# One queue of transfers in a mixture-of-experts loop: rows to add to ahead of W2's right half, token copies ahead of all sums

## The chip, the cores and the metric

The kernel runs on all 8 cores of one Trainium2 chip. Each core computes 2048 of the 16384 tokens on its own; there is no traffic between cores. The metric is the device time of the slowest core in microseconds (us).

## The reference

One layer with two parts, on x of shape (2, 8192, 2048), float32:

```
x = layernorm(x + attn(x)); x = layernorm(x + ffn(x))
attn: q = x Wq^T; v = x Wv^T; ret_t = lam * ret_(t-1) + v_t per head (16 heads of 128)
      out = layernorm(q * ret) * silu(x Wg^T); return out Wo^T
ffn:  rw = sigmoid(x Wg^T) over 8 experts; the 2 best, weights normed to sum 1
      per expert e: (silu(x W1[e]^T) * (x W3[e]^T) * weight) W2[e]^T, summed over the two
```

W1 and W3 are 1024 x 2048 per expert, W2 is 2048 x 1024. All weights arrive as float32 and are cast to bf16 on their way into SBUF by DMAs that POOL (GpSimd) issues.

## The kernel before

The first part, up to about 1090 us of the profiled execution, computes attention, the first layernorm and the router. For each expert its tokens are sorted into blocks of 256 slots by tables in HBM (`tabH`, written by `records`, read by `slots`). Then come NS = 23 **steps**, one block of 256 token slots of one expert each. Experts have two or three blocks, one expert behind the other; seven times the expert changes.

A step s has two phases on PE. In the **hidden** phase (`hidden`, line 1334) eight chunks `weS[0..7]` (W1 and W3 for 128 of the 1024 inner features each) are multiplied with the 256 tokens, which lie transposed in `xTS`; ScalarE takes the silu, VectorE multiplies (`gate`, line 1071) into `gTS`. In the **down** phase (`down`, line 1352) `gTS` is multiplied with W2 in eight sums r = 0 to 7 of 8 matmuls each: r = 0 to 3 give the left half of the 2048 outputs from chunks `weS[8]` and `weS[9]`, r = 4 to 7 the right half from `weS[10]` and `weS[11]`. The sums rotate through four PSUM banks, so sum r + 4 waits until VectorE has added sum r (`add_y`, line 1086) to the gathered rows in `accS`. Between the sums PE transposes the next step's tokens (`turn_x`, line 1318, four blocks a step, one PSUM bank), and VectorE copies each block to `xTS` (`copy_xt`, line 1066).

**Transfers.** `weight(s, c)` (line 504) reads chunk c of step s, 1 MiB in SBUF, 2 MiB of float32 in HBM. Where step s has the expert of s - 1, its indices are out of bounds and no byte moves, but the request passes through the queue. Chunks 5, 6 and 7 (`AHEAD`) go a step earlier to three buffers `stageS` (`weight_ahead`, line 498), from where VectorE copies them with `put` (line 1077). `tokens(s)` gathers token rows (line 537). `rows(s)` (line 550) gathers into `accS` the rows that step s adds to: x after the first layernorm, or, for a token's second expert, what its first expert's step wrote. It waits until step s - 1's sums are written to `rowsH` (`d_pw`; SP writes them, line 408), and until the finished rows of step s - 2 have landed in the output (`d_so`, since they leave from the same `accS` buffer). `finished(s, sub)` (line 559) scatters finished rows, and waits for the scatter before it to land.

All these but SP's writes are issued by POOL, one after the other in program order, into one queue (q0), which the 16 DMA engines serve in that order. POOL waits in `next_weight(c)` until step s has done with chunk c (`h_pe` for c < 8, `y_pe` for W2), then asks for the chunk of step s + 1. VectorE too works in program order, so an instruction that waits for a transfer holds up all behind it.

**The order before**, in POOL's step s: `slots(s + 4)`; chunks 0, 1, 2, 3; `rows(s)`; chunk 4; staged 5; tokens of s + 2; `finished(s - 1, 0)`; staged 6 and 7; chunks 8, 9 (behind the fourth sum); `finished(s - 1, 1)`; chunks 10, 11 (behind the eighth sum). VectorE's down phase is copy 0, sums 0 and 1, copy 1, sums 2 and 3, and so on; PE's has one transposed block ahead of sums 0, 2, 4 and 6. In step 0, VectorE has the `put` of step 1's three staged chunks behind gates 5, 6 and 7; they have the expert of step 0 here. Chunk 4 of step 0 is asked for before the last two `records`, chunks 5 to 7 behind the first `slots` and `tokens`, W2's four chunks behind `rows(0)` and `tokens(1)`.

## Time and profile before

| | us |
|---|---|
| median of 3 runs | 2288.88 |
| lowest and highest | 2282.86, 2404.32 |
| the profiled execution | 2277.76 |
| its span, slowest core (core 3) | 2276.2 |
| the other cores' spans | 2247.0 to 2272.6 |
| PE busy | 2010.5 (88%) |
| VectorE, ScalarE, POOL busy | 844.3, 539.8, 599.8 |
| packets of q0, share of 16 engines' span | 58.5% |

The span runs from the first to the last instruction of a core; the profiled execution's own time is 1.6 us longer. All rows below are of core 3. A line of a window gives its bounds, its length, the busy time and number of instructions of PE, PEld (weight loads), DVE (VectorE), ACT (ScalarE) and POOL, the granted share of TensorE's clock (1.00 is 2.4 GHz, 0.50 is 1.2 GHz), the mean busy share of the 16 DMA engines (packets overlap at the edges, so it can pass 1), and GB/s. A timeline's line has the start, the duration, the engine, the line of the kernel, the operation, what it writes and reads, and the engine's idle time before it with what ended it.

### The profile page before, as it was taken

Reading aid. Unit: us, or ns where it says so; the run is one execution under the profiler, and the core shown is the slowest. Engines: PE = TensorE matmul, PEld = TensorE weight load, DVE = VectorE, ACT = ScalarE, POOL = GpSimd, SP = SyncE. Lnnn points to the kernel's source line nnn. Section 1 sums busy time; section 2 is a strip of 40 time slices with the busy share of each in tenths; the row PEclk is TensorE's granted clock in tenths of the full one; section 3 lists DMA queues with packets and bytes.
Section 4 is the critical chain, followed back from the end, with each engine's and each line's share of the span. In section 5 each row is a group of like instructions: output and inputs, shape, how many; then the busy total and the mean of one; then the engine's idle time right before and its main releaser. Section 6 shows DMA issues by size and latency. Waiting matters only on the chain.

```text
span 2276.2 us, 35347 instructions; the slowest of 8 cores (2247.0 to 2276.2 us)
## 1 busy us (share of the span) xinstructions
PE 2010.5 (88%) x13326; PEld 1219.2 (54%) x13326; DVE 844.3 (37%) x2229; ACT 539.8 (24%) x689; POOL 599.8 (26%) x665
## 2 busy tenths in 40 slices
PE   4789999999999879996559898998989989797995
PEld 2234444444444334443537676776667766565673
DVE  0000053265468635655323343333433333232331
ACT  1111110011021124343013222332223322222233
POOL 2111100000000101111524443453435435243320
PEclk9899999999999989998779999999999999899998
DMA  9999734334432894444658959699597899959832
GB/s 152 151 169 169 129 66 73 67 65 73 69 54 38 143 217 163 159 162 124 147 112 185 198 151 197 172 200 204 158 200 181 194 204 208 227 170 206 203 149 82
DMA packets 98614, 340.99 MB, mean 150 GB/s; under 512 B 44176, under 2 KB 44176, under 8 KB 70032
## 3 DMA queue, kind: packets, MB, share of 16 engines
q0 software_dynamic: 84144, 247.91, 58.5%
q1 hardware_dynamic: 14304, 90.81, 10.8%
q8 instruction: 110, 1.80, 0.3%
q14 instruction: 56, 0.46, 0.1%
HBM read 827.62 MB, written 122.29 MB: 417 GB/s over the span
## 4 chain that ended last, share of the span: by engine, by line
PE 58%; DMA 25%; DVE 6%; issue 5%; ACT 4%; POOL 2%; another core or an unknown queue 0%; DVEq 0%; ACTq 0%; POOLq 0%
PE ps L1160 27%; PE ps L1334 17%; DMA outtm<-accS,recU 11%; PE ps L1352 9%; DMA accS<-rowsH,srcU 6%; DMA xring<-xpre 3%; DMA stageS<-wxT,widU 2%; PE ps L1259 1%; ACT xbS L685 1%; DVE xsS L924 1%; PE ps L1318 1%; DMA woS<-woT 1%; ACT L688 1%; DVE xbS L951 1%; ACT L696 1%
## 5 line engine op out<-in xcount | busy, mean ns | idle before, releaser
L1160 PE MATMUL ps<-xT,wring 128*128 128x512 bf16 x3072 | 686.8, 382 | 24.1 <-DMA wring<-wqT 15.1
L1334 PE MATMUL ps<-xTS,weS 128*128 128x256 bf16 x5888 | 648.2, 273 | 1.1 <-DVE xTS L1066 1.1
L1334 PEld LDWEIGHTS ps<-xTS,weS 128*128 128x128 bf16 x5888 | 576.8, 98 | 73.5 <-issue 1.3
L1160 PEld LDWEIGHTS ps<-xT,wring 128*128 128x128 bf16 x3072 | 296.8, 98 | 388.8 <-issue 46.6
L1352 PE MATMUL ps<-weS,gTS 128*128 128x512 bf16 x1472 | 352.1, 395 | 27.3 <-DVE gTS L1071 27.3
L504 POOL DMA_INDIRECT weS<-wxT,widU x198 | 198.0, 1000 | 298.1 <-PE ps L1352 115.6
L1352 PEld LDWEIGHTS ps<-weS,gTS 128*128 128x128 bf16 x1472 | 145.9, 102 | 194.9 <-issue 53.8
L1259 PE MATMUL ps<-woS,yS 128*128 128x512 bf16 x1024 | 229.7, 383 | 18.3 <-DMA woS<-woT 17.2
L1071 DVE TENSOR_TENSOR gTS<-silS,ps 128x256 bf16<-128x256 f32 x184 | 77.4, 421 | 446.6 <-ACT silS L704 444.6
L1086 DVE SCALAR_TENSOR_TENSOR accS<-ps,recS,accS 128x512 f32<-128x512 f32 x184 | 135.8, 749 | 247.6 <-DMA accS<-rowsH,srcU 127.6
L730 ACT ACTIVATE sqJ<-accS 128x2048 bf16<-128x2048 f32 x46 | 87.9, 1910 | 463.0 <-DVE accS L1086 463.0
L1259 PEld LDWEIGHTS ps<-woS,yS 128*128 128x128 bf16 x1024 | 98.7, 98 | 136.0 <-issue 24.4
L1318 PE MATMUL ps<-identb,xgS 128*128 128x128 bf16 x736 | 61.4, 232 | 108.1 <-DVE xTS L1066 87.6
L704 ACT ACTIVATE silS<-ps 128x256 f32<-128x256 f32 x184 | 70.7, 384 | 323.0 <-PE ps L1334 322.8
L1318 PEld LDWEIGHTS ps<-identb,xgS 128*128 128x128 bf16 x736 | 52.1, 104 | 127.5 <-issue 114.4
L666 ACT ACTIVATE sqS<-yS 128x512 bf16<-128x512 bf16 x64 | 40.3, 630 | 325.3 <-DVE yS L838 325.3
L498 POOL DMA_INDIRECT stageS<-wxT,widU x66 | 80.6, 1222 | 102.9 <-DVE weS L1077 88.0
L1077 DVE COPY weS<-stageS 128x4096 bf16<-128x4096 bf16 x69 | 87.8, 1273 | 41.5 <-DMA stageS<-wxT,widU 31.7
L518 POOL DMA_INDIRECT tabH<-recT,ridU x32 | 31.2, 976 | 268.5 <-DVE recT L911 253.2
L559 POOL DMA_INDIRECT outtm<-accS,recU x46 | 46.3, 1006 | 208.5 <-DMA outtm<-accS,recU 134.2
L763 DVE COPY ZS<-ps 16x512 f32<-16x512 f32 x4 | 2.7, 687 | 253.3 <-PE ps L1168 253.2
L716 ACT ACTIVATE accS<-accS,fnb,frs 128x2048 f32<-128x2048 f32 x46 | 95.8, 2085 | 0.7 <-DVE fnb L1114 0.7
(196 smaller groups left out, 1287.5 us busy)
## 6 DMA issues: line engine op xcount, KB each, us to landing
rowsH<-accS SPq DMA_DIRECT2D x46, 1024.0 KB, 14.3
xring<-xpre POOLq DMA_DIRECT2D x48, 512.0 KB, 8.8
wring<-wvT POOLq DMA_DIRECT2D x32, 512.0 KB, 5.3
xsS<-xtm SPq DMA_DIRECT2D x16, 1024.0 KB, 5.7
rowsH<-xsS SPq DMA_DIRECT2D x16, 1024.0 KB, 6.1
wring<-wqT POOLq DMA_DIRECT2D x24, 512.0 KB, 6.1
weS<-wxT POOLq DMA_DIRECT2D x9, 1024.0 KB, 32.2
xT<-xfm POOLq DMA_DIRECT2D x16, 512.0 KB, 34.8
```

Source lines behind the costliest of these rows:

```text
L498: po.indirect_dma_start(out=stageS[i][:], out_offset=None, in_=wx_d, in_offset=bass.IndirectOffsetOnAxis(one(widU, s * NCH + AHEAD[i]), 0) ...
L504: po.indirect_dma_start(out=weS[c][:], out_offset=None, in_=wx_d, in_offset=bass.IndirectOffsetOnAxis(one(widU, s * NCH + c), 0), bounds_c ...
L716: ac.activation(out=a, in_=a, func=AF.Identity, bias=one(fnb, q), scale=one(frs, q)).then_inc(of_act, 1)
L730: ac.activation(out=sqJ[:], in_=accS[2 * (s % 2) + sub][:], func=AF.Square, accum_out=one(fsq, 2 * s + sub)).then_inc(fq_act, 1)
L1071: dv.tensor_tensor(out=gTS[:, col(m % FT, SLOT)], in0=silS[m % 3][:], in1=ps[HB[m % 3]][:, SLOT:2 * SLOT], op=ALU.mult).then_inc(gg_ok, 1)
L1077: dv.tensor_copy(out=weS[AHEAD[i]][:], in_=stageS[i][:]).then_inc(m_ok, 1)
L1086: dv.scalar_tensor_tensor(out=a, in0=ps[YB[r % 4]][:], scalar=one(recS, 4 * q + 3), in1=a, op0=ALU.mult, op1=ALU.add, accum_out=one(fsm, 4 ...
L1160: mm = pe.matmul(out=ps[bank][:], lhsT=ring[n % NWR][:, kt * P:(kt + 1) * P], rhs=xk(c, kt), start=(kt == 0), stop=(kt == KT - 1))
L1259: mm = pe.matmul(out=ps[2 * (j % 2) + c][:], lhsT=ytok(kt, i), rhs=woS[kt][:, col(2 * pr + c)], start=(kt == 0), stop=(kt == KT - 1))
L1318: mm = pe.transpose(out=psb[bank][:, k * P:(k + 1) * P], in_=xgS[2 * (s % 2) + sub][:, kt * P:(kt + 1) * P], identity=identb[:])
L1334: mm = pe.matmul(out=ps[HB[m % 3]][:, w * SLOT:(w + 1) * SLOT], lhsT=weS[ft][:, o:o + P], rhs=xTS[:, col(kt, SLOT)], start=(kt == 0), stop ...
L1352: mm = pe.matmul(out=ps[YB[r % 4]][:], lhsT=gTS[:, o:o + P], rhs=weS[FT + NYC * nn + k][:, col(2 * q + c)], start=(ft == 0), stop=(ft == F ...
```

## The change

Five edits, all in the expert stage:

1. POOL: `rows(s)` moves ahead of chunks 2 and 3, behind chunks 0 and 1.
2. POOL: chunks 10 and 11 of step s are no longer asked for at the end of step s - 1, but in step s, behind `rows(s)` and ahead of chunks 2 and 3 of step s + 1.
3. PE and VectorE: the next tokens' four blocks are transposed ahead of sums 0, 1, 2 and 3, and VectorE copies all four before it adds any sum.
4. VectorE: the copies of step 1's staged chunks move from behind gates 5, 6 and 7 of step 0 to behind step 0's additions.
5. POOL: chunk 4 of step 0 is asked for together with chunks 5 to 7 instead of before the last two `records`.

```diff
-        early = NEAR + 1
         for t in range(NTOK - 2):
             records(t)
-        po.wait_ge(o_pe, 2 * NTOK)
-        for c in range(NEAR, early):
-            weight0(c)
         records(NTOK - 2)
...
-        for c in range(early, FT):
+        for c in range(NEAR, FT):
             weight0(c)
...
                     if c < FT:
                         po.wait_ge(h_pe, FT * s + c + 1)
                     else:
-                        po.wait_ge(y_pe, 8 * s + (4 if c < FT + NYC else 8))
+                        po.wait_ge(y_pe, 8 * s + 4)
                     weight(s + 1, c)
...
             next_weight(0)
             next_weight(1)
+            if s:
+                rows(s)
+
+                for c in (10, 11):
+                    po.wait_ge(y_pe, 8 * s)
+                    weight(s, c)
             next_weight(2)
             next_weight(3)
-            if s:
-                rows(s)
-            else:
+            if s == 0:
                 for i in range(3):
                     weight_ahead(1, i)
             next_weight(4)
...
             if s:
                 finished(s - 1, 1)
-            next_weight(10)
-            next_weight(11)
...
-                if more and ft in AHEAD:
+                if s and more and ft in AHEAD:
                     put(dv, s + 1, AHEAD.index(ft))
+
+            for n in range(4):
+                if more:
+                    copy_xt(dv, 4 * s + 4 + n)
             for r in range(8):
-                if more and r % 2 == 0:
-                    copy_xt(dv, 4 * s + 4 + r // 2)
                 add_y(dv, s, r)
+            if s == 0:
+                for i in range(3):
+                    put(dv, 1, i)
...
             for r in range(8):
-                if s + 1 < NS and r % 2 == 0:
-                    turn_x(pe, 4 * s + 4 + r // 2)
+                if s + 1 < NS and r < 4:
+                    turn_x(pe, 4 * s + 4 + r)
                 down(pe, s, r)
```

## Rows read from the trace of the kernel before

**Rows 1.** The page: the chain that ended last, by engine (share of the span).
```profile
PE 58%; DMA 25%; DVE 6%; issue 5%; ACT 4%; POOL 2%; another core or an unknown queue 0%; DVEq 0%; ACTq 0%; POOLq 0%
```

**Rows 2.** The list of waits, 1300 to 2276 us: total us, times, longest.
```profile
DVE accS L1086 <- DMA accS<-rowsH,srcU: 116.7, 21, 16.6
```

**Rows 3.** Windows of the loading steps: us, busy by engine, PEclk, DMA share, GB/s.
```profile
1508.23:1563.83 55.60, 46.50 (x353) 34.04 (x352) 17.11 (x46) 13.82 (x17) 20.13 (x19) 0.91 1.01 201
...
sum 392.56, PE 321.09 PEld 236.91 DVE 119.53 ACT 96.69 POOL 143.66; mean PE 45.87 PEld 33.84 DVE 17.08 ACT 13.81 POOL 20.52
```

**Rows 4.** The same of the steps behind them.
```profile
1563.83:1607.72 43.89, 43.71 (x354) 33.04 (x353) 17.17 (x46) 13.81 (x17) 22.49 (x21) 1.00 0.85 203
...
1851.75:1902.09 50.34, 46.17 (x353) 33.89 (x352) 17.16 (x46) 13.81 (x17) 22.01 (x20) 0.93 1.02 219
...
2114.12:2165.28 51.16, 45.83 (x354) 33.88 (x353) 16.99 (x46) 13.81 (x17) 20.77 (x19) 0.93 0.83 198
sum 328.47, PE 312.21 PEld 233.74 DVE 119.86 ACT 96.68 POOL 152.27; mean PE 44.60 PEld 33.39 DVE 17.12 ACT 13.81 POOL 21.75
```

**Rows 5.** The same of the seven single steps.
```profile
1182.97:1226.52 43.55, 43.55 (x354) 33.09 (x352) 17.27 (x46) 13.81 (x17) 21.14 (x20) 1.00 0.63 149
...
sum 304.82, PE 304.82 PEld 231.74 DVE 119.73 ACT 96.69 POOL 139.83; mean PE 43.55 PEld 33.11 DVE 17.10 ACT 13.81 POOL 19.98
```

**Rows 6.** POOL, steps 8, 9: start, us, line, operation [idle before <-releaser].
```profile
1516.15 0.99 POOL L504 DMA_INDIRECT weS<-wxT,widU  x1 [0.91 <-PE ps L1334]
...
1524.39 0.99 POOL L550 DMA_INDIRECT accS<-rowsH,srcU  x1 [0.27 <-issue]
...
1564.06 1.01 POOL L559 DMA_INDIRECT outtm<-accS,recU  x1 [15.87 <-PE ps L1352]
1565.34 1.01 POOL L504 DMA_INDIRECT weS<-wxT,widU  x1 [0.27 <-issue]
...
1583.42 0.99 POOL L550 DMA_INDIRECT accS<-rowsH,srcU  x1 [3.70 <-DMA outtm<-accS,recU]
```

**Rows 7.** Timeline of VectorE, step 0: the copies of staged chunks.
```profile
1116.48 1.23 DVE L1077 COPY weS<-stageS 128x4096 bf16<-128x4096 bf16 x1 [0.50 <-DMA stageS<-wxT]
...
1122.45 1.23 DVE L1077 COPY weS<-stageS 128x4096 bf16<-128x4096 bf16 x1 [4.25 <-DMA stageS<-wxT]
...
1129.03 1.23 DVE L1077 COPY weS<-stageS 128x4096 bf16<-128x4096 bf16 x1 [5.02 <-DMA stageS<-wxT]
...
1164.07 1.23 DVE L1077 COPY weS<-stageS 128x4096 bf16<-128x4096 bf16 x1 [31.70 <-DMA stageS<-wxT,widU]
```

**Rows 8.** POOL's requests for `accS` rows in step 4, by tile.
```profile
DMA to landing us min/median/max: 5.7/6.8/7.9
```

**Rows 9.** Timeline of PE in step 15, behind its wait.
```profile
1892.63 5.72 PE L1352 MATMUL ps<-weS,gTS 128*128 128x512 bf16 x16
```

**Rows 10.** A window of the same stretch, columns as in rows 3.
```profile
1893.00:1897.00 4.00, 4.00 (x11) 1.42 (x10) 2.18 (x6) 0.00 (x0) 0.00 (x0) 0.51 1.00 236
```

**Rows 11.** Timeline of POOL, steps 15 and 20: the first request for rows.
```profile
1873.53 1.65 POOL L550 DMA_INDIRECT accS<-rowsH,srcU  x1 [5.90 <-DMA outtm<-accS,recU]
...
2138.65 0.99 POOL L550 DMA_INDIRECT accS<-rowsH,srcU  x1 [8.64 <-DMA outtm<-accS,recU]
```

**Rows 12.** Timeline of VectorE, step 9: the first addition to the second rows.
```profile
1600.22 0.75 DVE L1086 SCALAR_TENSOR_TENSOR accS<-ps,recS,accS 128x512 f32<-128x512 f32 x1 [0.45 <-DMA accS<-rowsH,srcU]
```

**Rows 13.** Timeline of PE, step 13: the first two sums.
```profile
1780.88 3.62 PE L1352 MATMUL ps<-weS,gTS 128*128 128x512 bf16 x16
```

**Rows 14.** VectorE, step 13: the last staged copy, the first token copy.
```profile
1781.58 1.43 DVE L1077 COPY weS<-stageS 128x4096 bf16<-128x4096 bf16 x1
1782.92 0.67 DVE L1066 COPY xTS<-ps 128x1024 bf16<-128x1024 bf16 x1
```

**Rows 15.** Timeline of POOL: the first `slots`.
```profile
1092.93 1.06 POOL L526 DMA_INDIRECT rec2S<-tabH,rowU  x1 [2.07 <-DMA tabH<-recT,ridU]
```

**Rows 16.** Timeline of VectorE: the row numbers that `slots` uses.
```profile
1089.78 0.18 DVE L1016 CAST rowU<-rowF 128x23 uint32<-128x23 f32 x1
```
## The prediction, made before the changed kernel was run

> **What bounds the kernel now.** Start with the chain of waits [rows 1]: PE holds 58% of it, DMA 25%. Lateness of DMA is what an edit of the queue's order can reach. Next, the list of waits in the second half [rows 2]: VectorE waits 116.7 us for rows to add to (`accS`), far more than for any other DMA. Then the expert stage cut at the first `hidden` matmul of each step. A step costs PE 43.5 us when nothing is late. Seven steps read the next expert's weights while they compute; they take 392.6 us together, and the 16 DMA engines are busy all through them (share 1.01 in step 8) [rows 3]. The seven steps behind them take 328.5 us, at shares of 0.83 to 1.02 in the three shown [rows 4]. Steps 1, 4, 7, 10, 13, 18 and 21 take 43.55 us each, with a share near 0.6 [rows 5]. So the whole loss between step 1 and the last is 392.6 + 328.5 - 14 x 43.55 = 111 us, all of it in those seven pairs. I write L for the loading step of a pair and N for the next.
>
> Inside the pair of steps 8 and 9 [rows 6], POOL asks for `weS` chunks 0 to 3 from 1516.15 on, and for the rows at 1524.39, behind all four. VectorE adds them only behind those chunks, and PE idles meanwhile. But in step 9 the rows are asked for at 1583.42, and what POOL waited for there is the landing of output rows (`d_so`), not chunk 3. That output was asked for at 1564.06, behind chunks 8 and 9 in one queue. So L loses its time to the queue's order, while N ends at a time that the DMA engines set.
>
> **Step L.** Rows stand behind two chunks instead of four. Where chunks follow each other VectorE takes one every 6.0 to 6.6 us: the copies of three staged chunks, each of which waited for its landing, start at 1116.48, 1122.45 and 1129.03 [rows 7]; I take 6.3. The rows come 12.6 us earlier. VectorE needs them only behind four copies now. The idle time of L, 392.6 - 7 x 43.55 = 88 us, nearly goes: step 8 ends near 1508.2 + 44.9 = 1553.1 instead of 1563.8. POOL holds chunks 2 and 3 back while it waits for the output of the step before, but chunks 0 and 1 are queued by then and give DMA 12.6 us of work, so that costs nothing.
>
> **Step N.** What is late next is W2's right half. Today chunks 10 and 11 are asked for at the end of L, 18 us ahead of the rows [rows 6]; after the change they stand behind the rows, which still wait for the output. Its landing does not move: the same packets stand ahead of it, and the engines are full. The queue is empty when POOL is released. Where the queue is short, two requests 1.26 us apart need 7.9 us for the second to land [rows 8], so 9.2 us from the first. Two chunks follow: 12.6 us. Then PE has half of one sum and three more: 28 matmuls, and 16 last 3.45 us (the 3.62 shown [rows 13] with the overlap to the next taken off), so 6.05 us. Behind PE's wait in step 15 the granted clock was 0.51 (1.2 GHz), and 16 matmuls took 5.72 us, 2.1 more [rows 9, 10]. PE's wait for chunk 11 is longer than that in all but the earliest pairs, so I add 2.1. N ends 9.2 + 12.6 + 8.2 = 30.0 us after the request for rows. For steps 9, 15 and 20 that is 1613.4, 1903.5 and 2168.7 [rows 6, 11]; they end now at 1607.7, 1902.1 and 2165.3 [rows 4]: +5.7, +1.4 and +3.4. Mean 3.5, times 7: +24 us. Against it stands that packets of one request reach the 16 engines at different times, so that the queue is not quite empty. **Bounds:** below, if chunk 11 lands when the last rows land now (VectorE takes them at 1600.22 [rows 12]) and the clock holds, step 9 ends 1600.2 + 6.05 = 1606.3, 1.5 us early, -10 us in all. Above, chunks of 8.0 us, that is 3.4 us more per pair, +48 us. I take +21, near the worked value and a little toward the lower bound for that overlap.
>
> A chunk is 1 MiB in SBUF read as 2 MiB of float32. The Trainium skill, page "DMA: Bandwidth & Descriptors", section Specifications, puts the limit of HBM per core near 358 GB/s, which would make a chunk 5.9 us as an estimate, just under the spacing in [rows 7]. It speaks against the change as a whole: an order moves no byte faster. By it two chunks would cost 0.9 us less per pair, 6 us less in the sum. The same page, section Anatomy of one DMA, fits a DMA from POOL with 2.0 us and bytes at 436 GB/s; for 2 MiB of rows that is 6.8 us where [rows 8] has 9.2, and would take another 17 us off. The row decides.
>
> **Rows copied ahead of all sums.** In a step without lateness PE now turns the second block of token rows behind one sum instead of two. The first sum starts at 1780.88 [rows 13]; 8 matmuls are 1.73 us, so PE is there at 1782.61. VectorE ends the first copy at 1783.59, since a copy of a staged chunk (1.43 us) stands ahead of it [rows 14]. With the handover PE idles 1.1 us. At the other end the first addition starts behind the fourth copy, near 1789.7, and ends 0.2 us after PE wants its bank. So 1.3 us per step; the bounds are 1.0 (the wait for the first copy alone) and 1.6. In the pairs DMA sets the end and hides it. Seven single steps: +9 us. VectorE's work is the same in number. PE has four sums finished when rows are late, and no token copy waits for them any more; that shortens L, and is in its 44.9.
>
> **Step 0.** Today VectorE stands at the copy for step 1's first staged chunk for 31.70 us [rows 7], with three gates of step 0 behind it, and PE waits with it. That chunk is skipped (same expert) but its landing comes in the queue's order, at 1164.0, just behind chunk 11's. The change moves these copies behind the additions; PE can then sum as W2 lands, and ends behind chunk 11. Against this, chunk 4 no longer travels while DMA is quiet, but in the full queue: +6.3 us. Its 1 MB was in flight while POOL waited for records; `slots` started at 1092.93 though the row numbers were there at 1089.96 [rows 15, 16], so up to 2.7 us come back. Chunk 11 at 1164.0 + 6.3 - 2.7 = 1167.6, and 8.2 us behind it step 1 starts at 1175.8, against 1182.97 [rows 5]: -7 us. Bounds: -15 (chunk 4 hidden wholly, clock high) and -2. POOL then stands at `weight_ahead(2, 0)` until these copies, about 10 us longer than now, with step 2's tokens behind it; these are needed some 35 us later, so nothing waits.
>
> POOL issues the same number of requests, and SP's writes of `rowsH` only start earlier within the pair. The last step has no next weights, and its end is unchanged.
>
> **Sum.** -7 (step 0) + 9 (single steps) + 21 (pairs) = +23 us. The profiled execution took 2277.8 us (span 2276.2), 11 us less than the median of the runs shown, 2288.9, whose lowest is 2282.9. 2277.8 + 23 = 2301 on the profiled execution's scale; I set the level of the runs at 2282.9, the middle of these three, which is 5 us higher: **2306 us**, some 1% above that level. A measurement tells about 2% from no change, 46 us, so this counts as within 2%.
>
> **Rivals.** *The queue never runs empty* (chance 0.25): rows and chunks merely change places in N. For it: a request's packets spread over several us. Against: [rows 8], and POOL's 1 us per request. The pairs give -10, the sum is -8: 2275 us. *The idle time really goes* (0.06): W2's right half comes in time, both steps of a pair take 44.9: 721.0 - 628.6 = -92 us, in all -90: 2192 us. For it: single steps have DMA to spare [rows 5]. Against: the share is 1.0 through L [rows 3], and N's request waits for output which lands no sooner. *Slower than before by more than 2%* (0.11): W2's right half behind the rows costs much more than worked out. In N its chunks last 8.0 us and PE's clock stays at 0.5 for all 28 matmuls (+6 instead of 2.1): 7.3 us more per pair than worked out, 30.0 to 37.3, so 10.7 x 7 = +75, in all +77: 2360 us. It decides from +6.5 us per pair on. For it: DMA share 1.02 in step 15. Against: over the whole of step 15 the clock was 0.93 [rows 4], so the low stretch was short. *The rows come no earlier* belongs here too: in step 8 their request moves by about 1 us only, and all rests on the order in the queue. If that order isn't kept, L stays as it is and N hardly waits; that gives the time of the first rival, and is in its chance.
>
> **Chances and range.** Forecast 0.58, then 0.25, 0.06, 0.11. With the terms at their bounds the forecast's case runs from 2265 (-15 + 7 - 10) to 2340 (-2 + 11 + 48), the 5 us added. 8 in 10: 2266 to 2334, which takes in the first rival. Faster by over 2%: 0.06; within: 0.83; slower: 0.11.
>
> **What would show it.** Loading steps of 44 to 47 us, and next steps of 55 us and more with PE's longest wait ahead of `weS` matmuls of line 1352's kind, released by the DMA of `weS`, the clock near 0.5 behind it; the wait for `accS` rows nearly gone from VectorE's list. Single steps of 44.6 to 45 us. Step 1 starting near 1176. Wrong would be: next steps under 50 us (then my landing of chunk 11 is too late), or single steps of 43.5 us (then the copy is not in PE's way), or loading steps still near 55 us (then the queue's order is not what held the rows).

## The result, and the profile after

The comparable runs of the changed kernel lie between 2300.9 and 2321.2 us (six runs); their ratio to those of the kernel before is **1.0127, with a 95% interval of 1.0079 to 1.0175**. That is 29 us on 2283, where the prediction had 23, and within 2%. The median of ten runs is 2357.5 us (before: 2302.1), since some runs of either kernel are disturbed by a lower clock on one die; they are left out of every ratio here. A second comparison on another chip (below) gives 1.0161 [1.0069, 1.0252].

The profiled execution took 2314.8 us. Its slowest core is core 5, not core 3. The list of cores (span, mean granted clock):

```profile
core 3: 2295.1 us, clock 0.949
...
core 5: 2313.2 us, clock 0.953
```

So two things are to be explained: core 3, whose rows the prediction rests on, went from 2276.2 to 2295.1 (+18.9), and core 5 from 2257.7 to 2313.2. Core 3 first. Its windows, loading steps (one shown, and the sum of seven), the steps behind them, and the single steps; columns as in [rows 3]:

```profile
1511.23:1555.86 44.63, 43.86 (x354) 32.96 (x352) 17.26 (x46) 13.82 (x17) 19.20 (x17) 1.00 1.01 190
...
sum 312.81, PE 307.02 PEld 230.75 DVE 119.95 ACT 96.74 POOL 138.24; mean PE 43.86 PEld 32.96 DVE 17.14 ACT 13.82 POOL 19.75
...
1555.86:1617.00 61.14, 47.17 (x353) 33.53 (x352) 17.26 (x46) 13.82 (x17) 23.61 (x23) 0.86 0.75 174
...
sum 431.18, PE 333.99 PEld 235.64 DVE 120.25 ACT 96.65 POOL 160.83; mean PE 47.71 PEld 33.66 DVE 17.18 ACT 13.81 POOL 22.98
...
1171.09:1215.72 44.63, 43.86 (x354) 32.92 (x353) 20.46 (x49) 13.82 (x17) 32.00 (x29) 1.00 0.59 156
...
sum 313.54, PE 307.01 PEld 230.70 DVE 123.27 ACT 96.82 POOL 148.72; mean PE 43.86 PEld 32.96 DVE 17.61 ACT 13.83 POOL 21.25
```

Loading steps fell from 392.56 [rows 3] to 312.81, the steps behind them grew from 328.47 [rows 4] to 431.18: the pairs are +23.0 us. The single steps went from 304.82 [rows 5] to 313.54: +8.7. Step 1 starts at 1171.09 instead of 1182.97: -11.9. The tail is 0.9 us shorter. -11.9 + 8.7 + 23.0 - 0.9 = +18.9.

Note the DMA share: it was 1.01 and 0.85 in steps 8 and 9, and is 1.01 and 0.75 now. The queue runs empty in N, and two finer windows say where:

```profile
1580.00:1585.00 5.00, 5.00 (x49) 4.25 (x47) 1.95 (x4) 0.77 (x2) 0.00 (x0) 1.00 0.10 25
...
1600.00:1610.00 10.00, 3.21 (x8) 0.98 (x9) 0.00 (x0) 0.00 (x0) 3.91 (x4) 0.50 0.80 116
```

What POOL and PE do around it, in step 9 (timelines):

```profile
1572.21 1.01 POOL L559 DMA_INDIRECT outtm<-accS,recU  x1 [20.23 <-DMA outtm<-accS,recU]
...
1585.39 1.64 POOL L550 DMA_INDIRECT accS<-rowsH,srcU  x1 [7.07 <-DMA outtm<-accS,recU]
1587.30 0.99 POOL L550 DMA_INDIRECT accS<-rowsH,srcU  x1 [0.27 <-issue]
1588.56 0.99 POOL L504 DMA_INDIRECT weS<-wxT,widU  x1 [0.27 <-issue]
1589.82 0.99 POOL L504 DMA_INDIRECT weS<-wxT,widU  x1 [0.27 <-PE ps L1321]
...
1591.70 1.89 PE L1355 MATMUL ps<-weS,gTS 128*128 128x512 bf16 x8
1602.27 1.86 PE L1355 MATMUL ps<-weS,gTS 128*128 128x512 bf16 x4 [8.68 <-DMA weS<-wxT,widU]
1608.65 8.52 PE L1355 MATMUL ps<-weS,gTS 128*128 128x512 bf16 x28 [4.52 <-DMA weS<-wxT,widU]
```

POOL stands 7.07 us until finished rows have landed, the engines carry next to nothing from 1580 to 1585, and only then the rows and chunks 10 and 11 are asked for. PE has done the four sums of the left half by 1593.6, waits for chunk 10 and again for chunk 11, and works on at half its clock (0.50 from 1600 to 1610). In the list of waits this is the line that has taken the place of [rows 2]; VectorE's wait for the DMA of `accS` fell from 116.7 to 10.1 us:

```profile
PE ps L1355 <- DMA weS<-wxT,widU: 92.9, 17, 9.8
...
DVE accS L1084 <- DMA accS<-rowsH,srcU: 10.1, 7, 2.6
```

Now core 5. Here the steps are stretched in another way, by pauses in which PE waits for nothing that the trace shows (its list of waits, and its timeline at the start of step 1):

```profile
PE ps L1337 <- issue: 41.9, 77, 2.6
...
1171.33 10.75 PE L1337 MATMUL ps<-xTS,weS 128*128 128x256 bf16 x97
1182.39 0.27 PE L1337 MATMUL ps<-xTS,weS 128*128 128x256 bf16 x1 [0.31 <-issue]
...
1186.05 0.37 PE L1337 MATMUL ps<-xTS,weS 128*128 128x256 bf16 x1 [2.63 <-issue]
1188.24 0.37 PE L1337 MATMUL ps<-xTS,weS 128*128 128x256 bf16 x1 [1.81 <-issue]
```

Single matmuls stand 0.7 to 2.9 us apart for 14 us, where 97 in a row took 10.75. I call this **stutter**, and give as its size the `issue` lines in PE's list of waits behind the start of step 1. Cores 4, 5 and 7 show 34 to 50 us of it, core 6 25 us, cores 0 to 3 at most 0.5 us. It costs more than its pauses: step 1 takes 62.9 us on core 5, with 10.4 us of pauses and the granted clock at 0.86, and 44.6 us on core 3. The kernel before has 1 to 12 us of it on cores 4 to 7 in its own first profile, 21 us in all where the changed kernel has 158; a profile of each is too little to say that the change brings it. On the other chips used below it is cores 0 to 3 that have it. Stutter matters for how the experiments are read: the time of a run is that of its slowest core, and on those chips, with both dies' clocks above 0.935, it is one of cores 0 to 3 in every timed run of the changed kernels. So beside each ratio I give the change of **cores 4 to 7**: the median span of each over its kernel's timed runs with a granted clock above 0.935 on that die, less the same of the kernel before in the same comparison, and then the mean over the four cores. Of core 5, which has the order of steps of core 3 (seven pairs, seven single steps), I give the sums. Two things limit these figures. The ratios of e2, e5 and e6 rest on two executions of the new kernel each, those of e1, e7 and e11 on three. And the kernel before itself has a mean span of 2272.2 us on cores 4 to 7 in the comparison of e1 to e4, against 2257.5 in that of e5 to e8 (same chip) and 2259.0 in that of e9 to e12: 14 us apart with no change of the kernel. Differences below that, taken across comparisons, say little.

### The profile page after: what moved, and what is told of

It reads as the page before. It is cut to its first block, busy times and chain, and to the rows that moved or that the text cites. A ratio compares the mean times of both kernels' runs of the same rounds, so it can differ in the third digit from the quotient of the medians.

```text
span 2313.2 us, 35346 instructions; the slowest of 8 cores (2251.5 to 2313.2 us)
## 1 busy us (share of the span) xinstructions
PE 2043.6 (88%) x13326; PEld 1218.1 (53%) x13326; DVE 844.5 (37%) x2229; ACT 538.9 (23%) x689; POOL 591.9 (26%) x665
## 4 chain that ended last, share of the span: by engine, by line
PE 60%; DMA 17%; issue 7%; DVE 7%; ACT 4%; another core or an unknown queue 3%; POOL 2%; DVEq 0%; ACTq 0%; POOLq 0%
PE ps L1163 26%; PE ps L1337 19%; PE ps L1355 9%; DMA outtm<-accS,recU 8%; DMA xring<-xpre 3%; DMA weS<-wxT,widU 3%; DMA weS<-wxT 2%; PE ps L1262 1%; DVE xsS L922 1%; ACT xbS L683 1%; PE ps L1321 1%; DMA woS<-woT 1%; ACT L686 1%; DVE xbS L949 1%
## 5 line engine op out<-in xcount | busy, mean ns | idle before, releaser
L1337 PE MATMUL ps<-xTS,weS 128*128 128x256 bf16 x5888 | 677.8, 276 | 48.3 <-issue 41.9
L504 POOL DMA_INDIRECT weS<-wxT,widU x198 | 202.8, 1024 | 317.3 <-PE ps L1355 119.6
L1262 PE MATMUL ps<-woS,yS 128*128 128x512 bf16 x1024 | 229.5, 382 | 18.1 <-DMA woS<-woT 16.9
L728 ACT ACTIVATE sqJ<-accS 128x2048 bf16<-128x2048 f32 x46 | 87.9, 1911 | 424.2 <-DVE accS L1084 324.5
L1064 DVE COPY xTS<-ps 128x1024 bf16<-128x1024 bf16 x92 | 63.4, 689 | 131.0 <-PE ps L1321 98.5
L498 POOL DMA_INDIRECT stageS<-wxT,widU x66 | 71.8, 1088 | 144.7 <-DVE weS L1075 114.7
```

Source lines behind the costliest of these rows:

```text
L498: po.indirect_dma_start(out=stageS[i][:], out_offset=None, in_=wx_d, in_offset=bass.IndirectOffsetOnAxis(one(widU, s * NCH + AHEAD[i]), 0) ...
L504: po.indirect_dma_start(out=weS[c][:], out_offset=None, in_=wx_d, in_offset=bass.IndirectOffsetOnAxis(one(widU, s * NCH + c), 0), bounds_c ...
L728: ac.activation(out=sqJ[:], in_=accS[2 * (s % 2) + sub][:], func=AF.Square, accum_out=one(fsq, 2 * s + sub)).then_inc(fq_act, 1)
L1262: mm = pe.matmul(out=ps[2 * (j % 2) + c][:], lhsT=ytok(kt, i), rhs=woS[kt][:, col(2 * pr + c)], start=(kt == 0), stop=(kt == KT - 1))
L1337: mm = pe.matmul(out=ps[HB[m % 3]][:, w * SLOT:(w + 1) * SLOT], lhsT=weS[ft][:, o:o + P], rhs=xTS[:, col(kt, SLOT)], start=(kt == 0), stop ...
```

## Experiments

### 1. Which part of the change does what

The change taken apart. `e1_queue` is the kernel before with edits 1 and 2 alone:

```diff
             next_weight(1)
+            if s:
+                rows(s)
+                for c in (10, 11):
+                    po.wait_ge(y_pe, 8 * s)
+                    weight(s, c)
             next_weight(2)
             next_weight(3)
-            if s:
-                rows(s)
...
-            next_weight(10)
-            next_weight(11)
```

> The kernel before with the two edits of POOL's queue alone: rows behind chunks 0 and 1, chunks 10 and 11 of the step behind the rows. My theory (step N ends with W2's right half, which now stands behind rows that wait for output): loading steps fall to 43.5 us, the steps behind them rise to 57 to 68 us, the pairs lose some 22 us together, single steps keep 43.5 us, step 0 is as before; time up by 20 to 25 us, ratio 1.009 to 1.011. Rival (the loss is the copies' order and the chip's disturbances, the queue is neutral): pairs as before, ratio 0.997 to 1.003.

`e2_copies` is the kernel before with edit 3 alone:

```diff
+            for n in range(4):
+                if more:
+                    copy_xt(dv, 4 * s + 4 + n)
             for r in range(8):
-                if more and r % 2 == 0:
-                    copy_xt(dv, 4 * s + 4 + r // 2)
                 add_y(dv, s, r)
...
-                if s + 1 < NS and r % 2 == 0:
-                    turn_x(pe, 4 * s + 4 + r // 2)
+                if s + 1 < NS and r < 4:
+                    turn_x(pe, 4 * s + 4 + r)
```

> The kernel before with the order of token copies alone (all four ahead of the sums, on PE and on VectorE). My theory: single steps 44.6 instead of 43.5 us (+8 us in seven), and the pairs gain, since PE has all four transposed blocks done when the rows land and needs no copy behind two additions: 2 to 3 us at the end of each step behind a loading step, -14 to -20 us in all; time down by about 9 us, ratio 0.996. Rival (the copies cost in every step and give nothing back): +22 x 1.1 = +24 us, ratio 1.010.

`e3_step0` is the kernel before with edits 4 and 5 alone:

```diff
-        po.wait_ge(o_pe, 2 * NTOK)
-        for c in range(NEAR, early):
-            weight0(c)
...
-                if more and ft in AHEAD:
+                if s and more and ft in AHEAD:
...
+            if s == 0:
+                for i in range(3):
+                    put(dv, 1, i)
```

> The kernel before with step 0's two edits alone (the copies of step 1's staged chunks behind the additions; chunk 4 asked for with chunks 5 to 7). My theory: step 1 starts 10 to 12 us earlier, the rest as before, ratio 0.995. Rival (chunk 4 in the full queue, and POOL held until the late copies, cost what the earlier sums give): ratio 1.000.

`e4_old_place` is the changed kernel with edit 2 undone: chunks 10 and 11 again at the end of the step before, rows still behind two chunks.

```diff
             next_weight(1)
             if s:
                 rows(s)
-                for c in (10, 11):
-                    po.wait_ge(y_pe, 8 * s)
-                    weight(s, c)
...
+            next_weight(10)
+            next_weight(11)
```

> The changed kernel with chunks 10 and 11 back at the end of the step before; the rows stay ahead of chunks 2 and 3, the copies' order and step 0 as changed. My theory: the queue is never empty between output and rows, so the step behind a loading one ends with the rows, as before the change; loading steps 44.6 us; the pairs together 715 us or less instead of 735 us; step 0 keeps its gain and single steps their 1.1 us; time 15 to 25 us under the kernel before, ratio 0.990 to 0.994. Rival (POOL held at the rows' wait is what costs, wherever chunks 10 and 11 stand): as the changed kernel, ratio 1.010 or more.

Measured (before: core 5 of the kernel before in the profiles of two chips; the changed kernel's in section 4):

| | ratio, 95% | cores 4 to 7 | core 5: L | N | pairs | singles |
|---|---|---|---|---|---|---|
| before | 1 | 0 | 377.7, 366.4 | 324.5, 326.2 | 702.2, 692.6 | 306.4, 304.8 |
| e1_queue | 1.0104 [0.9979, 1.0228] | +23.7 | 304.8 | 429.4 | 734.3 | 304.8 |
| e2_copies | 1.0149 [1.0075, 1.0223] | -12.5 | 366.5 | 333.5 | 700.0 | 313.5 |
| e3_step0 | 1.0032 [0.9974, 1.0091] | -5.7 | 393.8 | 315.7 | 709.5 | 304.8 |
| e4_old_place | 0.9962 [0.9913, 1.0011] | -11.2 | 313.6 | 388.0 | 701.6 | 313.4 |

**The queue's order alone makes the cost, on cores 4 to 7.** e1 has the loading steps at 43.54 us each and N at 57.6 to 64.9 on core 5, with the wait of PE for `weS` (79.6 us) behind it, as in the changed kernel. Its ratio, 1.0104, takes in no change at its lower end, and cores 0 to 3, which stutter, lose 44.9 us. Undoing edit 2 alone (e4) takes the loss away: cores 4 to 7 stand at -11.2 us, 35 us below e1 in the same comparison. Its rival in the expectation, that the time stays at 1.010 or more, is refuted; the gain that I expected (15 to 25 us, ratio 0.990 to 0.994) is not there either, since the interval takes in no change. The wait in e4's N is another one: PE waits 56.8 us for VectorE's additions, and those for their rows.

**Token copies ahead of the sums** cost the single steps 8.7 us (313.5 against 304.8) as forecast. That they give more than this back in the pairs is not shown: cores 4 to 7 are at -12.5 us, but the pairs of core 5 took 700.0 us, between the 702.2 and 692.6 of the kernel before, and not the 14 to 20 us less that I expected; no profile of the kernel before belongs to this comparison. The ratio is +1.5% where I expected 0.996, a miss, and its interval takes in the 1.010 of the rival, that the copies give nothing back. The high ratio comes from core 3, whose median span is 2337.6 with these copies against 2293.6, on the die with the stutter.

**Step 0's two edits** (e3) missed their expectation as well: 0.995 was expected, and 1.0032 takes in the rival's 1.000. Section 4 takes them apart.

**The parts don't add up**: +23.7 - 12.5 - 5.7 = +5.5 us, and the whole has +22.3 on the same four cores of another chip (section 4). One reading is that the copies give nothing back once N ends at a landing of chunk 11, so that edit 3 leaves its +8.7 alone: 23.7 + 8.7 - 5.7 = 26.7. No run has edits 1 to 3 and nothing else, so this is argued, and the 14 us between comparisons are about as large as the gap.

### 2. Is it really W2's right half, and what sets its landing

`e5_no_right_half`, the changed kernel with

```diff
+        w_none = po.to_reg(0)
...
-                bounds_check=w_max, oob_is_err=False)
+                bounds_check=last if last is not None else w_max, oob_is_err=False)
...
-                    weight(s, c)
+                    weight(s, c, w_none)
```

> The changed kernel, but from step 1 on the two requests for W2's right half (chunks 10 and 11) carry indices out of bounds, so they pass through the queue and move no byte; the right half of the sums is then computed with step 0's weights. Theory (N waits for the right half, which lands behind the rows): with it gone nothing is late, both steps of a pair take 44.6 us, on core 3 the pairs go from 744 to 624 to 640 us, PE's list of waits has no DMA of weS above 10 us, and the time is about 115 us less than the changed kernel's: ratio to the kernel before 0.955 to 0.965. Rival A (the rows in N, which wait for the output to land, are late as well, and the right half only comes last in the row): N falls to about 50 us only, VectorE's wait for accS rows comes back with 30 us or more, pairs 660 to 670, ratio 0.970 to 0.980. Rival B (PE's wait for weS is not the right half's): pairs stay above 720, ratio above 1.0.

Cores 4 to 7: -62.9 us against the kernel before, spans of 2191 to 2200 in the profile. Core 6's PE, behind the start of step 1, has this list of waits:

```profile
PE ps L1323 <- DVE xTS L1066: 15.5, 19, 1.0
PE ps L1357 <- DMA weS<-wxT,widU: 13.4, 5, 4.9
```

and on core 5 the pairs fell to 647.4 us, 7 above the 624 to 640 that I expected: thirteen of the fourteen steps took 44.6 to 48.5, and step 17 took 56.8. PE's wait for `weS` is 17.0 us there, not below 10, and VectorE's for the rows 7.7, not 30. So the theory is right in the main on these four cores, and rivals A and B fall there. (The run takes the bytes away and not only the place in the queue; that the place does it is what e1 and e4 show.) **But the ratio is 1.0052 [0.9964, 1.0139]**, a plain miss where 0.955 to 0.965 was expected: on cores 0 to 3 the mean change is +3.9 us, from -17.9 on core 2 to +21.2 on core 3. Core 1 in the profile has a span of 2305.6 with only

```profile
PE ps L1339 <- issue: 53.9, 79, 1.8
```

and no wait for a DMA worth naming. So a kernel without the whole wait is still left, on this chip, with a die that stutters.

`e7_after_output`, the changed kernel with the second scatter of finished rows ahead of chunks 8 and 9, on a semaphore of its own:

```diff
-            if s or sub:
-                po.wait_ge(d_so, 16 * (2 * s + sub))
+            if s:
+                po.wait_ge(d_so[sub], 16 * s)
...
+            if s:
+                finished(s - 1, 1)
             next_weight(8)
             next_weight(9)
-            if s:
-                finished(s - 1, 1)
```

> The changed kernel with one more edit: the second scatter of finished rows is asked for directly behind staged chunks 6 and 7, ahead of chunks 8 and 9, and has a semaphore of its own, so that it needn't wait for the first to land. Theory (in N the rows wait for this output to land, the queue runs empty meanwhile, and the right half stands behind them): the rows of N are asked for some 8 us earlier, right behind chunks 0 and 1, the queue stays full, and chunk 11 lands 5 to 8 us earlier in each of seven pairs. Pairs on core 3 from 744 to 690 to 710 us, ratio to the kernel before 0.988 to 0.997. Rival (the engines are full in the pair, so the order at that place doesn't matter): rows are asked for earlier, chunk 11 lands at the same time within 2 us, pairs above 730, ratio 1.008 to 1.015.

POOL and PE on core 5, step 9, which starts at 1551.61:

```profile
1567.51 0.98 POOL L551 DMA_INDIRECT accS<-rowsH,srcU  x1 [6.98 <-DMA outtm<-accS,recU]
...
1592.74 1.86 PE L1357 MATMUL ps<-weS,gTS 128*128 128x512 bf16 x4 [3.40 <-DMA weS<-wxT,widU]
1597.57 8.27 PE L1357 MATMUL ps<-weS,gTS 128*128 128x512 bf16 x28 [2.97 <-DMA weS<-wxT,widU]
```

The rows are asked for 15.9 us into the step. In the changed kernel on core 5 of the next comparison, whose step 9 starts at 1560.38, it is 27.6:

```profile
1587.94 0.99 POOL L550 DMA_INDIRECT accS<-rowsH,srcU  x1 [7.02 <-DMA outtm<-accS,recU]
...
1609.61 8.38 PE L1355 MATMUL ps<-weS,gTS 128*128 128x512 bf16 x28 [3.67 <-DMA weS<-wxT,widU]
```

Chunk 11 is used 46.0 us into the step instead of 49.2, and the pairs of core 5 are 701.5 instead of 727.2. Cores 4 to 7 are at -4.8 us instead of +22.3. So the landing of the output is the point at which the queue ran empty, as the prediction has it. But 12 us of earlier rows bring only 3.2 us of earlier chunk 11 in this step, where 5 to 8 were expected: the engines still have the chunks ahead of the rows to finish (DMA share 1.02 around the request, 1566 to 1571, against 0.29 from 1584 to 1588 in the changed kernel). The ratio, 1.0133 [1.0056, 1.0211], misses the 0.988 to 0.997 of the theory and lies in the rival's range; it is once more that of cores 0 to 3 (+16.9 us).

### 3. The single steps, and three attempts at a better order

`e6_put_later` is e4 with the third staged copy behind the first token copy:

```diff
-                if s and more and ft in AHEAD:
+                if s and more and ft in AHEAD[:2]:
...
                     copy_xt(dv, 4 * s + 4 + n)
+                if s and more and n == 0:
+                    put(dv, s + 1, 2)
```

> The kernel with chunks 10 and 11 asked for at their old place, and one more edit: VectorE's copy of the third staged chunk stands behind the first token copy instead of ahead of it. Theory (the 1.0 us that each single step lost is PE's wait for the first token copy, which stands behind that staged copy): single steps go from 44.6 to 43.6 to 43.8 us, PE's list of waits loses VectorE's xTS, pairs as with the old place alone, ratio about 0.993. Rival (four transposed blocks in a row through one PSUM bank cost it, wherever the staged copy stands): single steps stay at 44.4 us or more, ratio 0.996.

The first single step of core 5, and the sum:

```profile
1175.94:1219.64 43.70, 43.70 (x354) 33.02 (x353) 20.43 (x49) 13.83 (x17) 28.98 (x26) 1.00 0.56 141
...
sum 305.86, PE 305.86 PEld 231.15 DVE 121.32 ACT 96.85 POOL 149.72; mean PE 43.69 PEld 33.02 DVE 17.33 ACT 13.84 POOL 21.39
```

305.9 against 313.4: PE's wait for the first token copy is the whole cost, and the rival (four blocks in a row) falls. In the changed kernel it is this line, the second block of transposes, late by 0.77 us, with nothing like it in a single step before:

```profile
1542.29 0.61 PE L1321 MATMUL ps<-identb,xgS 128*128 128x128 bf16 x8 [0.77 <-DVE xTS L1064]
```

In the time it shows only as 0.9949 [0.9856, 1.0041] (cores 4 to 7: -7.2), no better than e4; the 7.5 us are below what these comparisons tell apart.

`e8_output_earlier` is e6 with the edit of e7. `e9_output_old_copies` is e8 with edit 3 undone (token copies ahead of every second sum, staged copies as before).

> The kernel with chunks 10 and 11 at their old place and the third staged copy behind the first token copy, and the second scatter of finished rows asked for behind staged chunks 6 and 7, ahead of chunks 8 and 9, on a semaphore of its own. Theory (what is left in N is the rows, asked for late since this output lands behind chunks 8 and 9): the rows of N are asked for some 7 us earlier, PE's and VectorE's waits for accS rows fall from some 57 us to below 25, pairs on an undisturbed core from 702 to 665 to 680 us, ratio to the kernel before 0.975 to 0.985. Rival (DMA is full throughout the pair and gives back elsewhere what comes earlier here): pairs 695 to 702, ratio 0.990 to 0.996.

> The kernel before with rows behind two chunks instead of four, the second scatter of finished rows ahead of chunks 8 and 9 on a semaphore of its own, and the two edits of step 0; token copies as before, one ahead of every second sum. Theory (with rows early in the loading step, the token copies' place no longer matters, and single steps keep 43.6 us): loading steps 44 to 46 us, pairs on an undisturbed core 695 to 702 us, single steps 304.8, ratio 0.990 to 0.996, like the kernel with all token copies first. Rival (the fourth token copy still stands behind sums that wait for rows, so PE idles at the next hidden phase): loading steps 50 us or more, pairs as before, ratio 0.996 to 1.000.

e8: **0.9939 [0.9875, 1.0003]**, -12.2 us on cores 4 to 7 and -12.7 on cores 0 to 3, the only order of the queue with both dies below the kernel before, though its interval just takes in no change. Yet its pairs on core 5 are 699.3, not 665 to 680: the rows of step 9 are asked for 16.8 us into the step where it was 31.4 in e4 (more than the 7 us that I had hoped for), and yet N is as long as in e4 and PE still waits 60.8 us for additions that wait for them. The rival's ratio (0.990 to 0.996) was right, the theory's 0.975 to 0.985 was not. e9: 1.0008 [0.9955, 1.0061]. Its loading steps (306.0) and single steps (304.8) came as the theory had it, but pairs are 714.7, and its list of waits names why:

```profile
DVE accS L1084 <- DMA accS<-rowsH,srcU: 117.6, 16, 19.5
...
PE ps L1320 <- DVE xTS L1064: 73.0, 8, 12.6
```

A token copy stands behind additions that wait for rows, so the copies' place does matter, in N instead of L. That half of my theory is wrong, and it is where edit 3 earns something.

The kernel before, e2, e3, e4, e6, e7, e8 and e12 all have 692 to 710 us of pairs on core 5, however L and N share it and whatever PE waits for last. e1 and the changed kernel, where the queue runs empty, lie above (734.3, 727.2), and e9 a little (714.7); only e5, with fewer bytes, lies below. The engines' share of time says how these belong together. Over the pair of steps 8 and 9 on core 5, the kernel before (e10) and the changed one (e11) have

```profile
1493.18:1589.37 96.19, 89.88 (x706) 66.89 (x704) 34.24 (x92) 27.61 (x34) 42.28 (x40) 0.96 0.94 201
```

```profile
1515.75:1617.82 102.07, 90.90 (x705) 66.51 (x704) 34.04 (x92) 27.61 (x34) 43.18 (x40) 0.93 0.88 187
```

and over all seven pairs a DMA share of 0.946 against 0.904. Share times length gives 655 and 658 us of busy engines: of the 34.6 us that the changed kernel adds to its pairs on this core, 32 are time in which the engines stand idle. e1 has 668 us at a share of 0.91, the other runs that move all bytes 651 to 681 us at 0.93 to 0.96, e5 568. So the loss is the time in which the queue is empty, and an order that leaves it as full as before has little more to give. Busy time is not quite a constant: on core 3 of the first profiles it fell from 684 to 666 us, and so 41 us more of idle engines cost its pairs only 23.0. No run changed the bytes in small steps, so how the pairs grow with them is not shown.

### 4. The two kernels side by side, and step 0

`e10_before_again` and `e11_after_again` are the kernel before and the changed kernel as they are. `e12_late_copies` is the kernel before with edit 4 alone:

```diff
-                if more and ft in AHEAD:
+                if s and more and ft in AHEAD:
...
+            if s == 0:
+                for i in range(3):
+                    put(dv, 1, i)
```

> The kernel before, profiled on this chip. On cores 0 to 3 of the last profiles, all of changed kernels, PE idles 30 to 94 us in the hidden phases with nothing that it waits for in the trace (releaser issue); the first profile of the kernel before has 0 to 12 us of it. Theory (it belongs to the die, not to the change): cores 0 to 3 show 20 us or more of it here too, cores 4 to 7 next to none; ratio 0.996 to 1.004. Rival (the changed orders bring it): below 15 us on all eight cores.

> The changed kernel, on the same chip as the kernel before just now. Theory (pairs +23, single steps +9, step 0 -12 us on an undisturbed core): on core 5, which had 702 us of pairs in the first profile, 720 to 735 us of pairs and 313 to 315 of single steps, and its span 15 to 25 us above that of the kernel before; ratio 1.008 to 1.015. Rival (the longer time came from the die with idle PE, which was another one there): undisturbed cores within 6 us of before, ratio as large or small as the disturbed die makes it.

> The kernel before with only the copies of step 1's staged chunks moved behind step 0's additions. The two edits of step 0 together brought step 1 forward by 11.9 us where -7 was forecast: -10.6 from these copies and +3.6 from asking for chunk 4 later. Theory A (the forecast's split): alone the copies bring -10 to -11.5, step 0 on core 3 from 74.6 to some 64 us, and the later chunk 4 cost next to nothing. Theory B (chunk 4's place gave the rest): alone the copies bring 7 to 9 us only, step 0 near 67 us, the rest comes from an earlier first hidden matmul. Ratio 0.995 to 0.998 in both.

**The stutter belongs to a die.** The kernel before has it too here: 40 and 36 us on cores 0 and 1, 8 and 16 on 2 and 3, at most 1 us on cores 4 to 7. PE's lists of core 0 and of core 5 (its whole list):

```profile
PE ps L1334 <- issue: 26.3, 51, 2.0
PE ps L1318 <- issue: 12.3, 12, 2.2
```

```profile
PE ps L1318 <- DVE xTS L1066: 58.2, 13, 9.4
```

That supports the theory, though cores 2 and 3 are under the 20 us that I expected. The changed kernel has 35, 59, 23 and 43 us on the same four cores, some 60% more in all, and on the first chip it was 158 us against 21. From one profile each this is no proof that the change brings more of it; cores 0 to 3 lose 31.4 us to the change and cores 4 to 7 22.3, which points the same way.

**On the undisturbed die the forecast's account of the waits holds.** e11: 1.0161 [1.0069, 1.0252]; cores 4 to 7 +22.3 us. Sums of core 5, N of the kernel before and N of the changed one:

```profile
sum 326.20, PE 311.84 PEld 233.07 DVE 120.21 ACT 96.62 POOL 149.95; mean PE 44.55 PEld 33.30 DVE 17.17 ACT 13.80 POOL 21.42
```

```profile
sum 414.07, PE 327.39 PEld 234.03 DVE 120.13 ACT 96.56 POOL 158.44; mean PE 46.77 PEld 33.43 DVE 17.16 ACT 13.79 POOL 22.63
```

+87.9 us in N, and L went from 366.4 to 313.1, -53.3: pairs +34.6. That is above the 18 to 33 us that I expected from 702 (it was 692.6 here); single steps 313.7, +8.9. The two profiled spans of core 5 are 43 us apart where 15 to 25 was expected, but the kernel before was profiled in a short execution of this core (2239.2 us, its median is 2253.1; the changed kernel 2282.1 and 2280.8): by the medians it is 27.8.

**Step 0.** Mean start of step 1 over the eight cores: 1181.0 before, 1172.3 changed, 1167.2 with the late copies alone. So the late copies bring -13.7 us and chunk 4's later request costs +5.0, together -8.7. The same mean over the first two profiles is 1180.3 and 1173.9: -6.4. These figures hold what came ahead of step 0, whose own start differs by some 10 us between cores. Its length does not: the mean of eight cores is 73.7 and 73.1 us in the two profiles of the kernel before, 59.9 with the late copies alone, and 66.0 to 67.0 in the nine profiles of kernels with both edits. By that the late copies bring -13.2 us and chunk 4 costs +6.7, together -6.5. Theory A's idea that the later chunk 4 costs next to nothing is wrong, and theory B too; core 3 of the first profile had only come off well. With the late copies alone PE runs through the hidden phase of step 0 on core 5 without the pauses that the changed kernel has there:

```profile
1103.88 29.60 PE L1337 MATMUL ps<-xTS,weS 128*128 128x256 bf16 x256 [1.05 <-DVE xTS L1066]
```

```profile
1106.82 14.13 PE L1337 MATMUL ps<-xTS,weS 128*128 128x256 bf16 x128 [1.05 <-DVE xTS L1064]
1123.90 3.65 PE L1337 MATMUL ps<-xTS,weS 128*128 128x256 bf16 x32 [2.96 <-DVE gTS L1069]
```

e12: 0.9984 [0.9939, 1.0029], just above the 0.995 to 0.998 expected; cores 4 to 7 -9.4, cores 0 to 3 -8.2. With e8 it is the best of what ran; neither is told from no change. e8 with edit 5 undone, which these rows recommend, was not run.

## Why the prediction was right, and where it was off

- **Outcome.** +23 us forecast, 1.0%; 1.0127 and 1.0161 measured, +22.3 us on the undisturbed die of the second comparison, +18.9 on core 3 of the profile. None of the rivals came: not *queue never runs empty* (DMA share 0.10 ahead of the rows), not *idle time really goes*, and not the loss above 2%, though the second interval reaches to 2.5%.
- **Loading steps**, 44.9 forecast: 44.6. VectorE's wait for rows went from 116.7 us [rows 2] to 10.1 on core 3. (Chunk 0 of step 8 is asked for at 1514.24, 1.9 us before the 1516.15 that the prediction names for it; no term rests on that.)
- **Steps behind them: the mechanism.** 30.0 us were worked out from the request for rows to the end of N; on core 3 it is 28.5 to 32.1 in the seven pairs, 31.0 in the mean (31.6 in step 9, from 1585.39 to 1617.00). In step 9 chunk 11 is in use 23.3 us after the request where 21.8 was worked out, and the 28 matmuls behind it take 8.4 where 8.2 was. The clock at 0.50 behind the wait is there as in [rows 9, 10].
- **Steps behind them: the sum, in part luck.** "Its landing does not move" has to be read from the start of the pair, since all of it is shifted by then. Read so, the request for rows comes 0.7 to 1.8 us earlier than before in five pairs (75.2 to 74.2 us behind the start of step 8), 1.5 later in one, and 5.9 earlier in step 20. The pair of steps 8 and 9 grew by 6.3 us (5.7 forecast) and that of 14 and 15 by 2.1 (1.4 forecast), but that of 19 and 20 shrank by 4.1 where +3.4 was forecast. The four pairs that were not worked out grew by 3.4 to 5.8 and filled the gap: +23.0 for 21. That 24 was taken down to 21 for an overlap of packets has no support in this: from the request to the end it took longer than worked out, not shorter. And the busy time of the engines in these pairs happened to fall by 18 us (section 3 of the experiments).
- **On another core the landing does move.** On core 5 of the second comparison the request for rows comes 3.0 us later in the pair, in the mean of seven, and N ends 30.1 us behind it. The pairs grow by 34.6 us, within the bounds (-10 to +48) but not 21. The step of the prediction that fails there is the landing that "does not move".
- **The rate of chunks.** 6.3 us each were taken. Between PE's starts on chunk 10 and on chunk 11 there are 6.38 us in step 9 of the changed kernel, 5.54 in that of e11 and 4.83 in that of e7. The Trainium skill, "DMA: Bandwidth & Descriptors", section Specifications, has some 358 GB/s from HBM per core, 5.9 us as an estimate for 2 MiB: two of these three spacings are shorter, though the packets of one chunk may overlap those of the one before. The same page's fit for a DMA from POOL (Anatomy of one DMA) gave 6.8 us for 2 MiB of rows; in step 9 the second rows landed 9.7 us after the first request, so [rows 8] with 9.2 was the better guide.
- **Single steps**, +9: +8.7, and e6 shows the mechanism by taking it away.
- **Step 0**, -7: -6.4 and -8.7 as means of eight cores for the start of step 1 (-6.7 and -6.5 for the length of step 0), -11.9 on core 3. The two terms inside were both sized too small and their errors cancel: by the lengths the copies bring -13.2 (-10.8 in the prediction's sum) and chunk 4 costs +6.7 (+3.6, from 6.3 less the 2.7 that would come back). The 6.7 is a whole chunk; whether the 2.7 come back in an earlier start of step 0, its mean start does not tell (1106.5 and 1106.9, 1107.9 and 1105.7).
- **What the prediction did not have**: that another core may set the time. All its rows are of core 3, the slowest before. In the profile after, core 5 is 18 us slower than core 3, and by stutter rather than by the change's own waits. That the time of the slowest core rose by 29 us, near the 23 forecast for core 3, is luck to that extent: another core with another loss sets it. In the second comparison the stuttering cores lose 31.4 us and the others 22.3, which happen to lie close. The profiled execution alone (2277.8 to 2314.8, +37) would have spoken for half as much again.

## What to carry to other kernels

Where one in-order queue serves everything, moving a late transfer ahead makes the one behind it late; before the move, look for what the moved request waits for (here the landing of an output) and where the queue would stand empty meanwhile. Two cures took the loss away here: to leave the late transfer where it was (e4), and to let the landing come earlier (e7, one more semaphore); neither, nor both (e8), is clearly faster than the kernel before. Where the engines are busy 95% of a stretch, look first for the time in which they stand idle. And when a kernel runs on eight cores, read each experiment per core and per die before you read its ratio: without W2's right half four cores gained 62.9 us and the time of the slowest did not fall.

## What was not expected of the hardware

- **PE stutters on one die.** Up to 92 us per core in the expert stage (e1's core 0), with no wait in the trace, on cores 4 to 7 of the first chip and 0 to 3 of two others, for the kernel before as well. It isn't the gather of rows: in e3 it starts 7.0 to 8.0 us into most single steps, more than 8 us ahead of the first request for rows (16.7 to 18.5 us). In e5 the packets of queue q8, of the kind "instruction", take a median of 965 ns on core 1 that stutters and 921 ns on core 5 that doesn't, with 63 of them behind the start of step 1 on either. Its place moves with POOL's order though PE's code of the hidden phase is the same (some 14.5 to 15.1 us into most single steps in the changed kernel and e7, about 8 in e4 and e8, where its first pause is mostly 0.2 to 0.5 us long). That points at what POOL asks for at that time; what it is, is open, and no run here took it away.
- **Fewer bytes need not help a stuttering core**: without W2's right half cores 4 to 7 gained 62.9 us, and cores 0 to 3 nothing that shows (+3.9 in the mean, four executions).
- **Chunks can come 4.8 us apart** (2 MiB of float32 each; PE's starts behind its two waits in e7), where [rows 7] have 6.0 and 6.6. It is one spacing, and packets of one chunk may overlap those of the one before.
